# One more relation of a graph layer moved from direct products to seven half-size products

## The edit

R0, the number of direct relations, goes from 4 to 3, so five relations use the seven half-size products. The weight sums grow from 32 to 40 steps; two are made in each turn of the sort, in six buffers instead of three, and none are left for after the sort. The sums of quarters of x that the first half-size products need are begun in the last turns of the sort (in relation 2's second half), before the counts are read; the other sums come after the last direct tile, in a new order, with the first chunks of weights for the ring between them. The left operand of the fourth product (made from s4sum, in the place of a21) is now made before that of the fifth. The counts are stored at the end of the direct part. The two ring buffers change places.

```diff
-        R0 = R // 2
+        R0 = 3
-        TS, TQ = 3, HALF // 2
+        TS, TQ = 6, HALF // 2
...
                 def relation(r, first=False, last=False):        # ScalarE
                     if r == 1:
                         act.wait_ge(places_ready, 1)
-                        t_load(0)
-                        t_load(1)
+                        for m in range(4):
+                            t_load(m)
...
-                def t_turn(m):
-                    t_store(m - 1)
-                    if m + 1 < T_STEPS:
-                        t_load(m + 1)
+                def t_turn(g):
+                    for m in (2 * g - 2, 2 * g - 1):
+                        if m < T_STEPS:
+                            t_store(m)
+                    for m in (2 * g + 2, 2 * g + 3):
+                        if m < T_STEPS:
+                            t_load(m)
...
+                act.wait_ge(inv_ready, 1)
+                act.dma_start(INV.rearrange("(a b) c -> a (b c)", b=BT), inv[:]).then_inc(inv_stored, 16)
                 for n in range(SN):
...
-                        if n == 0 and i in (2, 4):
-                            sum_hi(i // 2 + 1)
+                        for m, at in enumerate(((0, 4), (0, 4), (1, 0), (2, 1))):
+                            if at == (n, i):
+                                sum_hi(m)
...
+                CHUNKS_AT = ((), (0,), (1, 2), (3, 4), (5,), (6, 7))   # VectorE
+                def sums_early(part):
+                    if part == 3:
+                        for i in range(TS):
+                            dve.wait_ge(t_moved[i], t_stored[i])
+                        step1(both(s4sum, a21h, a21l, ALU.add))
+                        step1(both(s4sum, s4sum, a22h, ALU.add))
+                    if part == 4:
+                        step1(both(s4sum, s4sum, a22l, ALU.add))
+                        step1(both(s2sum, s4sum, a11h, ALU.subtract))
+                    if part == 5:
+                        both(s2sum, s2sum, a11l, ALU.subtract).then_inc(s_raw, 1)
...
                                 columns(r, h * SG1 // 2 + part, g == 0)
-                                t_make(g)
+                                for m in (2 * g, 2 * g + 1):
+                                    if m < T_STEPS:
+                                        t_make(m)
...
+                            if last and h == 1:
+                                for c in CHUNKS_AT[part]:
+                                    chunk_lo(c)
+                                sums_early(part)
...
                 dve.wait_ge(y_ready, FIRST_HALF)
                 step(both(s3sum, a11h, a21h, ALU.subtract))
                 step(both(s3sum, s3sum, a21l, ALU.subtract))
+                dve.wait_ge(x21_moved, 32)
                 both(s3sum, s3sum, a11l, ALU.add).then_inc(s_raw, 1)
+                less_hi(0, s2hi, s2lo, s2sum)
+                chunk_lo(8)
+                chunk_lo(9)
+                less_hi(1, a21h, a21l, s4sum)
+                dve.wait_ge(s_ready, 2)
+                step(both(s4sum, a12h, s2hi, ALU.subtract))
+                chunk_lo(10)
+                chunk_lo(11)
+                step(both(s4sum, s4sum, s2lo, ALU.subtract))
+                both(s4sum, s4sum, a12l, ALU.add).then_inc(s_raw, 1)
                 less_hi(2, s3hi, s3lo, s3sum)
+                chunk_lo(12)
+                chunk_lo(13)
+                less_hi(3, s4hi, s4lo, s4sum)
+                chunk_lo(14)
+                chunk_lo(15)
...
-                        if 1 <= n < SN - 1 and i < KH:
+                        if 3 <= n < SN - 1 and i < KH:
                             chunk_lo(KH * (n + 1) + i)
...
-                LEFT_READY = (0, 0, 1, 4, 2, 3, 0)
+                LEFT_READY = (0, 0, 1, 2, 4, 3, 0)
```

More of the change, by code:

```diff
@@ L222, in build_program @@
         s3sum = summed_at("s3sum", OFF_W1 + 10 * KB)
-        xlo_sum = nc.alloc_sbuf_tensor_at("xlo_sum", [P, KC, NP], F32, offset=OFF_T + 4 * KC * NP)
         z1w = Zone(OFF_W1, 32 * KB)
@@ L231, in build_program @@
         raw = nc.alloc_sbuf_tensor_at("raw_chunk", [P, raw_n, HALF], F32, offset=OFF_STAGE)
-        ring_hi = [nc.alloc_sbuf_tensor_at(f"ring_hi{i}", [P, KH, HALF], F32R, offset=OFF_W0 + 16 * KB * i)
+        ring_hi = [nc.alloc_sbuf_tensor_at(f"ring_hi{i}", [P, KH, HALF], F32R, offset=OFF_W0 + 16 * KB * ((i + SN) % 2))
                    for i in range(2)]
-        ring_lo = [nc.alloc_sbuf_tensor_at(f"ring_lo{i}", [P, KH, HALF], F32R, offset=OFF_W0 + 16 * KB * i + 8 * KB)
+        ring_lo = [nc.alloc_sbuf_tensor_at(f"ring_lo{i}", [P, KH, HALF], F32R, offset=OFF_W0 + 16 * KB * ((i + SN) % 2) + 8 * KB)
                    for i in range(2)]
@@ L241, in quarter @@
             return x[:, b * KH:(b + 1) * KH, a * HN:(a + 1) * HN]
-        s1sum = quarter(xlo_sum, 1, 0)
         LEFT = ((quarter(xhi, 0, 0), quarter(xlo, 0, 0)), (quarter(xhi, 0, 1), quarter(xlo, 0, 1)),
@@ L259, in build_program @@
         LF = 4
-        t_moved, list_moved, list_back, w_gathered = xin[6:6 + TS], pool_moved[:LF], pool_moved[LF], pool_moved[:2]
-        inv_stored = xin[6 + TS]
+        t_moved, list_moved, list_back, w_gathered = xin[6:] + xin[:2], pool_moved[:LF], pool_moved[LF], pool_moved[:2]
+        inv_stored = sem("counts_stored")
         SCOLS = EFULL + (EREST > 0)
@@ L754, in relation @@
                             if last and h == 1:
-                                if j in (3, 6):
-                                    sum_hi((3, 6).index(j))
                                 if j < 8:
@@ L764, in relation @@
                                         t_turn((r - 1) * SG1 + part)
[L765 to L769, removed]
                 def t_time(part):
@@ L806, in sum_hi @@
                 def sum_hi(m):
-                    hi, total = ((s2hi, s2sum), (s4hi, s4sum), (s3hi, s3sum), (LEFT[3][0], s1sum))[m]
-                    act.wait_ge(s_raw, m + 1)
+                    hi, total = ((s2hi, s2sum), (LEFT[3][0], s4sum), (s3hi, s3sum), (s4hi, s4sum))[m]
+                    if m == 0:
+                        act.wait_ge(list_back, 32)
+                        act.wait_ge(inv_stored, 16)
+                    act.wait_ge(s_raw, (1, 2, 2, 3)[m])
                     nc.scalar.activation(hi[:], total[:], ACT.Copy).then_inc(s_hi, 1)
@@ L1077, in _ @@
                 edge_places()
[L1079 to L1087, removed]
-                                t_make(g)
[L1089 to L1098, removed]
+                SPLIT_PARTS = (0, 1, 3, 4)
+                assert T_STEPS <= 2 * SORT_R * SG1 and SORT_R == R0 - 1
                 def chunk_lo(c):
@@ L1115, in _ @@
                 (a11h, a11l), (a12h, a12l), (a21h, a21l), (a22h, a22l) = LEFT[0], LEFT[1], LEFT[3], LEFT[6]
[L1116 to L1146, removed]
@@ L1147, in _ @@
-                chunk_lo(7)
+                CHUNKS_AT = ((), (0,), (1, 2), (3, 4), (5,), (6, 7))
[10 more added lines that the diff above has]
+                        both(s2sum, s2sum, a11l, ALU.subtract).then_inc(s_raw, 1)
@@ new lines, in relation @@
+                def relation(r, sorts, start=False, last=False):
+                    for h in range(2):
+                        for part in range(SG1 // 2):
+                            if sorts:
+                                g = (r - 1) * SG1 + h * SG1 // 2 + part
+                                columns(r, h * SG1 // 2 + part, g == 0)
+                                for m in (2 * g, 2 * g + 1):
+                                    if m < T_STEPS:
+                                        t_make(m)
+                            if part in SPLIT_PARTS and not (start and h == 0) and not (last and h == 1):
+                                split_lo(*((r, 1) if h == 0 else (r + 1, 0)), SPLIT_PARTS.index(part))
+                            if last and h == 1:
+                                for c in CHUNKS_AT[part]:
+                                    chunk_lo(c)
+                                sums_early(part)
@@ L1148, in _ @@
+                relation(0, False, start=True)
+                for r in range(1, R0):
+                    relation(r, True, last=(r == R0 - 1))
+                step = step1
+                dve.wait_ge(cols_used, SG1 * SORT_R)
+                step(v.tensor_scalar(inv[:], COUNT_BANK[:, 0:BT], 1.0, None, ALU.max))
+                v.reciprocal(inv[:], inv[:]).then_inc(inv_ready, 1)
                 dve.wait_ge(y_ready, FIRST_HALF)
@@ L1150, in _ @@
                 step(both(s3sum, s3sum, a21l, ALU.subtract))
+                dve.wait_ge(x21_moved, 32)
                 both(s3sum, s3sum, a11l, ALU.add).then_inc(s_raw, 1)
[L1152 to L1155, removed]
-                less_hi(2, s3hi, s3lo, s3sum)
-                less_hi(3, a21h, a21l, s1sum)
+                less_hi(0, s2hi, s2lo, s2sum)
[8 more added lines that the diff above has]
+                both(s4sum, s4sum, a12l, ALU.add).then_inc(s_raw, 1)
+                less_hi(2, s3hi, s3lo, s3sum)
+                chunk_lo(12)
```

(3 more changed lines are left out.)

## The computation

```python
# x: (1250, 1024); 21250 edges of 8 types; weight: (8, 1024, 1024)
msgs = x[src]
out = x @ root + bias
for r in range(8):
    mask = (edge_type == r)
    sums = segment_sum(msgs * mask[:, None], dst, num_segments=n)
    cnt = segment_sum(mask, dst, num_segments=n)
    out = out + (sums / maximum(cnt, 1.0)[:, None]) @ weight[r]
z = concatenate([out, x], axis=1) @ w_gate + b_gate
h = tanh(out) * z + x * (1.0 - z)          # x is layer-normalised here
# then x + h, a second layer norm, and 8 experts of a gated feed-forward, top 2
```

## Baseline

| what | value |
|---|---|
| median of three runs (lowest, highest) | 1907.28 us (1902.94, 1923.23) |
| profiled execution, its span | 1923.28 us, 1921.5 us |
| TensorE matmuls busy | 1696.1 us, 88% of the span |
| VectorE, ScalarE, GpSimd busy | 1038.7, 613.0, 856.8 us |
| queue that ScalarE issues (q10) | 34960 packets, 33.60 MB, 5.6% of 16 DMA engines' span |
| TensorE waiting for "issue" at the direct product's three lines | 44.8, 42.6, 41.7 us |

### Its profile

One profiled execution on the slowest core, in us unless ns is written; L12 is line 12 of the kernel. 1 busy time (PEld: TensorE's weight loads), 2 busy tenths in 40 slices (PEclk: granted clock), 3 DMA queues, 4 the chain that ended last, 5 costly groups with the idle time before them and its releaser, 6 DMA issues. The chain is left out here.

```text
span 1921.5 us, 21615 instructions
## 1 busy us (share of the span) xinstructions
PE 1696.1 (88%) x7728; PEld 1381.8 (72%) x7728; DVE 1038.7 (54%) x1435; ACT 613.0 (32%) x895; POOL 856.8 (45%) x702
## 2 busy tenths in 40 slices
PE   7997212699999999999999999999989995999997
PEld 6885101488888888888887878787867884878785
DVE  8542000244436643424345999999988988543400
ACT  3211000111112312121213666666552111445453
POOL 1037777100027756563023566666636551454542
PEclk9998555799999999999999999999989996999999
DMA  5245011256663244444437898988984444868653
GB/s 200 83 138 171 1 39 29 88 189 200 214 217 120 79 137 144 124 143 124 144 123 291 304 307 287 301 282 286 301 284 153 165 144 163 257 170 236 166 110 56
DMA packets 170903, 334.73 MB, mean 174 GB/s; under 512 B 24738, under 2 KB 73938, under 8 KB 170800
## 3 DMA queue, kind: packets, MB, share of 16 engines
q1 hardware_dynamic: 89792, 173.23, 26.5%
q0 software_dynamic: 46048, 126.51, 22.5%
q10 hardware_dynamic: 34960, 33.60, 5.6%
HBM read 236.35 MB, written 96.93 MB: 173 GB/s over the span
## 5 line engine op out<-in xcount | busy, mean ns | idle before, releaser
L1378 POOL DMA_INDIRECT edge_w<-INV,edges x184 | 208.1, 1131 | 339.9 <-DMA INV<-inv 207.1
L1402 POOL DMA_INDIRECT gathered<-Y,edges x184 | 242.1, 1316 | 169.0 <-PE banks L1567 124.1
L1429 PE MATMUL banks<-whi,xhi 128*128 128x512 f32 x640 | 258.0, 403 | 45.3 <-issue 44.8
L1430 PE MATMUL banks<-wlo,xhi 128*128 128x512 f32 x640 | 255.0, 398 | 43.0 <-issue 42.6
L1431 PE MATMUL banks<-whi,xlo 128*128 128x512 f32 x640 | 255.1, 399 | 41.7 <-issue 41.7
L854 ACT ACTIVATE ghi<-gathered,edge_w 128x1024 fp32r<-128x1024 f32 x184 | 211.1, 1152 | 139.1 <-DMA gathered<-Y,edges 99.4
L1216 DVE SCALAR_TENSOR_TENSOR glo<-gathered,edge_w,ghi 128x1024 fp32r<-128x1024 f32 x184 | 236.2, 1284 | 23.8 <-ACT ghi L854 23.1
L712 ACT ACTIVATE y_out<-banks 128x512 f32<-128x512 f32 x80 | 47.6, 597 | 499.6 <-PE banks L1431 328.3
L1367 POOL DMA_INDIRECT SORTED<-entry,place_at x167 | 164.6, 986 | 61.1 <-issue 48.4
L1430 PEld LDWEIGHTS banks<-wlo,xhi 128*128 128x128 f32 x640 | 123.3, 193 | 77.0 <-issue 53.6
L1431 PEld LDWEIGHTS banks<-whi,xlo 128*128 128x128 f32 x640 | 123.0, 192 | 74.5 <-issue 49.7
(11 more groups left out here) (331 smaller groups left out, 3427.1 us busy)
## 6 DMA issues: line engine op xcount, KB each, us to landing
raw<-in_L_ffn_w SPq DMA_DIRECT2D x24, 1024.0 KB, 9.8
Y<-y_out SPq DMA_DIRECT2D x80, 256.0 KB
t_set<-in_L_gnn_weight ACTq DMA_DIRECT2D x64, 256.0 KB
TW<-t_set ACTq DMA_DIRECT2D x64, 256.0 KB
raw_chunk<-TW SPq DMA_DIRECT2D x64, 256.0 KB
w_stage<-in_L_gnn_weight SPq DMA_DIRECT2D x30, 512.0 KB
raw_chunk<-in_L_gnn_weight SPq DMA_DIRECT2D x48, 256.0 KB
Y<-half_v SPq DMA_DIRECT2D x40, 256.0 KB
```

The source lines that it names most:

```text
L1378: nc.gpsimd.indirect_dma_start(out=edge_w[:, t:t + 1], out_offset=None, in_=INV, in_offset=bass.IndirectOffsetOnAxis(ap=edges[:, t, 2:3], ...
L1402: nc.gpsimd.indirect_dma_start(out=gath[t % GR][:], out_offset=None, in_=Y, in_offset=bass.IndirectOffsetOnAxis(ap=edges[:, t, 0:1], axis= ...
L1429: pe.matmul(psum[slot][:], xhi[:, k, at], whi[h][:, k], start=(k == 0), stop=False)
L1430: pe.matmul(psum[slot][:], xhi[:, k, at], wlo[h][:, k], start=False, stop=False)
```

## A guess before measuring

The prediction took TensorE to set the time where the change acts: 1907.3 - 13.6 + 5 = 1899 us, set to 1897 for spare room on both queues. Range: 1880 to 1918 us, 8 times in 10.

## On the chip

Faster: a run takes 5.2% less time than it did.

The kernel after takes 1857.99 us, the median of ten runs (1807.10 to 1885.66); the kernel before takes 1916.19 us, the median of ten (1902.94 to 1926.56). The ratio is 0.948, with a 95% interval from 0.943 to 0.954; it compares the fastest runs of each kernel, and the kernel after spreads over 4%, so the medians over all runs show a smaller gain, 0.970. It is faster, by much more than the 0.5% forecast.

What follows compares the result with a forecast made beforehand.

Steps and rivals of the forecast that it cites:

- Neither the scatter nor the matmuls of that stretch are changed, so I take this hole to stay: Relation 1, 190 to 240 us: TensorE, busy only 11.35 us beside GpSimd's scatter, was claimed to stay that way.
- 3 us for queue waits: Weight sums in the sort's turns: 3 us added for waits from nearly full DMA queues and a scatter slower at its start.
- forecast -13.6 us: One relation converted on TensorE's path: 20 direct tiles, 108.8 us, become seven products of five tiles, 95.2 us.
- The third half-size product: Its weight chunks come behind long sums on VectorE; 2 us added for this.
- The feared path: Turns with sums: ScalarE's issues near 2 us, TensorE waits some 2 us in 15 turns, about 1925 us; slower by over 1%: 0.17.

## Looking back

### Why the prediction was wrong

The main cause of the gain is a hole that got shorter: a stretch in relation 1 or 2 in which TensorE issues a matmul mostly every 2.80 us instead of every 0.23 us, while GpSimd scatters the edge list. It cost 172 us in the trace before and 80 us in the trace after, 92 of the 100 us by which the two spans differ. What shortened it is the doubled transfers of the weight sums: made two steps a turn in the kernel before, with no relation converted, they alone took 56 us off its median.

- **The step that failed** was "Neither the scatter nor the matmuls of that stretch are changed, so I take this hole to stay". The two are unchanged as instructions, but the scatter's pace is not. Beside denser transfers its steps take longer and wait more for the landings of earlier ones. In the profile, before and after, the 167 steps are

```profile
L1367 POOL DMA_INDIRECT SORTED<-entry,place_at x167 | 164.6, 986 | 61.1 <-issue 48.4
L1366 POOL DMA_INDIRECT SORTED<-entry,place_at x167 | 180.7, 1082 | 72.0 <-issue 46.4
```

  which is 16 us more of busy time; the waits for landings grew from 10.5 to 23.5 us. In the kernel before, the scatter ran at one step each 1.27 us almost without a pause from 161 us on, and the hole opened at 174 us (GpSimd's timeline, then the windows):

```profile
171.73 0.96 POOL L1367 DMA_INDIRECT SORTED<-entry,place_at  x1 [0.30 <-issue]
173.00 0.97 POOL L1367 DMA_INDIRECT SORTED<-entry,place_at  x1 [0.30 <-issue]
```

```profile
168.00:174.00 6.00, 6.00 (x28) 4.82 (x26) 1.16 (x2) 0.00 (x0) 4.75 (x5) 1.00 0.62 180
174.00:180.00 6.00, 2.20 (x14) 1.54 (x14) 0.00 (x0) 0.60 (x1) 4.41 (x5) 1.00 0.03 1
```

  In the kernel after, the sums' doubled transfers hold the DMA share at 0.98 from 136 to 288 us; the scatter's steps are then 1.64 us apart in the mean, with at most five spacings in a row at 1.27, and the hole opens only when they stay 1.27 us apart, from 288 us on:

```profile
282.00:288.00 6.00, 5.83 (x30) 4.42 (x29) 4.59 (x10) 0.00 (x0) 4.78 (x5) 1.00 0.96 291
288.00:294.00 6.00, 4.09 (x15) 2.67 (x16) 0.00 (x0) 0.60 (x1) 4.74 (x5) 1.00 0.17 53
294.00:300.00 6.00, 3.52 (x11) 1.92 (x11) 0.00 (x0) 0.00 (x0) 4.51 (x5) 0.99 0.02 1
```

- **The denser sums, from both sides.** The kernel before with only the sums made two steps a turn took 1862.9 us instead of 1919.1, with no relation converted. The kernel after with the sums back at one step a turn in relation 1 (12 of the 40 steps left out) took 1906.7 us (0.993 of before), and its hole was back at 184 us. The kernel before with useless loads alone took 1887.3 us, and its hole opened at about 217 us: transfers as such delay the hole. From 174 to 210 us its scatter steps were 1.65 us apart, those of the kernel before 1.27. That transfers act only by slowing the scatter is read from such traces; no run holds the pace fixed and changes the transfers. How much VectorE's further steps slow the scatter was not separated either.
- **What the hole needs** is the scatter at full pace. With a 0.54 us GpSimd instruction ahead of each scatter step, and nothing else changed, the kernel before took 1757.7 us, 0.916 of its time, with relation 1 and 2 at 113 us each and no hole in its trace. With the scatter held back until relation 1 had ended, the hole moved to relation 2 and cost 196 us there.
- **Why it lasts** is argued, not shown: with TensorE slow, tiles hardly end, ScalarE starts few transfers (DMA share 0.13 between 288 and 378 us of the kernel after), and nothing slows the scatter. What the traces show is the end: the hole closed 8 to 20 us after the scatter's last step in every trace that had one. So its cost is the time from its opening to that end, and the opening decides. This also fits the wide spread of the kernel after: its runs' mean clock was 0.960 at 1807 us and 0.939 at 1886 us, as with a longer hole, but only one of them has a trace.
- **A cost counted the wrong way round.** The prediction took 3 us for queue waits and "for a scatter that gets slower at its start". The scatter did get slower (its last step came at 369.9 us instead of 342.8), and that came with the gain and not with a loss.
- **What held.** A direct relation is 20 tiles of 5.44 us and seven half-size products are 35 of 2.72 us: forecast -13.6 us, measured -12.3 us between the stages' ends (109.2 against 96.9). The third half-size product did wait for a weight chunk behind VectorE's sums; forecast 2 us, measured about 1 us, by the gap in TensorE's timeline:

```profile
472.50 0.50 PE L1524 MATMUL banks<-ring_hi,s2hi 128*128 128x512 f32 x1 [0.99 <-DVE ring_lo L1084]
```

- **The feared path** (with nearly full DMA queues each of ScalarE's issues takes near 2 us, and the kernel about 1925 us) did not come: an issue took 0.72 and 0.68 us in the median, and relation 1 with two steps a turn took 112.9 us, no more than a relation with one.

### What to carry to other kernels

A hole that the profile explains by nothing ("issue", with every other engine but one idle) is not a constant of the program: ask what runs beside it, and treat that engine's pace as part of the change. Moving the suspect in time and putting a short instruction between its steps are two edits of one or two lines; here the second took 8.4% off the kernel before, more than the change itself. A sum of tiles forecasts a converted product well, but it says nothing about a stall whose cause is not understood, so the range has to hold the whole stall.

### What the runs showed of the hardware

- Beside a GpSimd scatter of 128 entries of 12 bytes a step, at one step each 1.27 us, TensorE issued mostly one matmul in 2.80 us. At one step each 1.8 us it stayed full. Full pace alone did not open the hole at once: in the kernel before, TensorE stayed full beside it from 161 to 174 us. And the hole outlived the last step by 8 to 20 us.
- TensorE's clock fell after the matmuls had thinned out: in the kernel after it still read 1.00 from 288 to 294 us, when TensorE already did 4.09 us of 6, and 0.50 from 300 us on. It does not account for the 2.80 us: just behind the hole, from 379 to 381 us and still at 0.50, matmuls started 0.43 us apart.
- The hole is no lock step with the scatter: 2.80 us is not a multiple of 1.27. But the matmuls in it start at multiples of some 0.70 us from each other (before, from 182.53 us on: 2.80, 1.40 and 2.10 us). What has this step is open.
- GpSimd's later gathers of the edge weights, 0.94 us each in the median, ran beside a full TensorE. But in the kernel after they came 1.7 us apart in the mean (184 from 446 to 762 us), slower than the scatter in the hole, so they do not show whether other indirect transfers at its pace would do the same.
- The Trainium skill, "DMA: Bandwidth & Descriptors", section "SWDGE vs HWDGE vs iDMA", says that software on GpSimd builds the descriptors for GpSimd's own transfers, while those of ScalarE and SyncE are made in hardware. The traces agree as far as they go: GpSimd is busy 0.97 us for a scatter step.
- The Trainium skill, "Runtime: NRT & Kernel Launch", section "Instruction fetch mechanics", says that an engine's instructions are refilled in blocks of 16 KiB. The profile agrees on the size (queue q8 of the kernel after: 64 packets, 1.05 MB); but from 174 to 361 us of the kernel before that queue moved nothing, so the matmuls of the hole were not waiting for such a block to arrive. Whether the hole has to do with the delivery of instructions in another way no run here shows. How the scatter holds up TensorE's issue stays open, and so does what, beside the full pace, lets the hole open.
